# Two-layer attention and expert kernel: in the first attention layer each batch is routed in a chunk of its own instead of two batches at a time

**Trace summary.** How to read it: one execution, slowest core, us unless ns; L and a number is a source line. 1 busy time by engine, 2 the same in 40 slices (tenths; PEclk the granted TensorE clock), 3 DMA queues, 4 the chain that set the end, 5 groups by cost and what they waited for, 6 DMA issues and landing times. The chain is left out here.

```text
span 1373.0 us, 26781 instructions
## 1 busy us (share of the span) xinstructions
PE 1076.2 (78%) x7619; PEld 700.7 (51%) x7619; DVE 798.0 (58%) x2801; ACT 547.1 (40%) x1316; POOL 643.7 (47%) x807
## 2 busy tenths in 40 slices
PE   5269889989989867499769962787877269999993
PEld 4136656656656544366556641344444236666662
DVE  2266687887787745244334434567776635555554
ACT  2116555556555546144334430333334123333331
POOL 2323326566565663376546654344664722232221
PEclk9999999999999978799979985568678579999997
DMA  7977554564554131444554433543211111111115
GB/s 169 219 208 162 125 108 101 122 151 108 122 145 114 66 97 56 136 124 125 147 131 120 123 100 116 150 143 98 78 56 44 59 41 43 41 40 45 41 41 194
DMA packets 136876, 147.79 MB, mean 108 GB/s; under 512 B 23552, under 2 KB 122048, under 8 KB 134880
## 3 DMA queue, kind: packets, MB, share of 16 engines
q1 hardware_dynamic: 120608, 111.90, 32.7%
q0 software_dynamic: 16128, 34.18, 7.4%
HBM read 74.30 MB, written 64.24 MB: 101 GB/s over the span
## 5 line engine op out<-in xcount | busy, mean ns | idle before, releaser
L884 POOL DMA_INDIRECT y_dram<-region x159 | 153.0, 962 | 106.6 <-ACT region L1087 74.4
L1051 ACT ACTIVATE region<-bank 128x512 f32<-128x512 f32 x256 | 139.0, 594 | 38.0 <-PE bank L1818 37.3
L871 POOL DMA_INDIRECT xs_dram<-region,slot_no x128 | 124.8, 975 | 60.6 <-issue 36.9
L929 POOL DMA_INDIRECT y_dram<-region,meta_i x71 | 68.2, 960 | 180.1 <-ACT region L1180 177.0
L1377 DVE TENSOR_REDUCE nmax<-bank 128x2 f32<-128x512 f32 x128 | 87.9, 687 | 50.5 <-PE bank L1791 48.5
L1721 DVE COPY region<-bank 128x512 f32<-128x512 f32 x71 | 49.1, 692 | 81.7 <-PE bank L2163 81.7
L2153 PEld LDWEIGHTS bank<-region 128*128 128x128 f32 x568 | 68.8, 191 | 34.2 <-issue 34.2
L2153 PE MATMUL bank<-region 128*128 x568 | 82.0, 287 | 0.9 <-DVE region L1721 0.9
L1624 DVE TENSOR_REDUCE nmax<-bank 128x8 f32<-128x512 f32 x64 | 44.1, 691 | 63.3 <-PE bank L2030 62.4
L2177 PE MATMUL bank<-region 128*128 x142 | 74.5, 607 | 1.1 <-ACT region L1164 1.1
L1790 PE MATMUL bank<-region 96*128 96x512 bf16 x128 | 52.0, 406 | 28.2 <-DMA region<-own_k_scr 21.4
(11 more groups left out here) (338 smaller groups left out, 2845.4 us busy)
## 6 DMA issues: line engine op xcount, KB each, us to landing
region<-xs_dram SPq DMA_DIRECT2D x160, 102.0 KB
region<-own_q_scr SPq DMA_DIRECT2D x16, 768.0 KB
region<-kc_scr SPq DMA_DIRECT2D x2, 3072.0 KB, 17.1
own_q_scr<-q_parts SPq DMA_DIRECT2D x32, 192.0 KB, 2.8
region<-own_k_scr SPq DMA_DIRECT2D x32, 192.0 KB
region<-q_parts SPq DMA_DIRECT2D x96, 64.0 KB, 2.3
region<-xs_dram SPq DMA_DIRECT2D x71, 68.0 KB
own_q_scr<-q_parts SPq DMA_DIRECT2D x32, 128.0 KB, 2.8
```

Of the source, the lines that this page charges most:

```text
L871: pool.indirect_dma_start(out=xs0_dram, out_offset=where, in_=xr[:, i % RING, :], in_offset=None)\
L884: pool.indirect_dma_start(out=y0_dram, out_offset=where, in_=tile_y0[:, i % NBUF0, :], in_offset=None)\
L929: pool.indirect_dma_start(out=y_dram, out_offset=where, in_=tile_y[:, q, :], in_offset=None)\
L1051: act.activation(PR_OWN[u % 4][:, i, :], tr_ps[i][:, :], ACT.Exp, scale=SCALE).then_inc(O.probs[i], 1)
```

**Old kernel.**

| | value |
|---|---|
| time, median of 3 runs | 1380.64 us (1377.46 to 1386.01) |
| time of the profiled execution | 1374.68 us |
| its span | 1373.0 us |
| PE (TensorE matmul) busy | 1076.2 us, 78% |
| DVE (VectorE) busy | 798.0 us, 58% |
| ACT (ScalarE) busy | 547.1 us, 40% |
| POOL (GpSimd) busy | 643.7 us, 47% |
| maxima of the scores, first and last start | 72.5 us and 465.3 us |
| counting products for the six pairs start at | 195.4, 247.5, 299.4, 351.0, 403.8, 453.4 us |

**Computes.**

```python
x = x + L0_xattn(layernorm(x), ctx)      # self attention (causal) plus cross attention, 16 heads of 8
x = x + L0_ffn(layernorm(x))             # 32 experts, 4 for each token, plus a shared expert
x = x + L1_xattn(layernorm(x), ctx)
x = x + L1_ffn(layernorm(x))             # 8 experts, 2 for each token

# inside L0_ffn: the route of each token
scores = sigmoid(tokens @ router_weight.T)
sfc = scores + router_bias
group_scores = top_k(sfc.reshape(T, 4, 8), 2)[0].sum(-1)     # 4 groups of 8 experts
# the best 2 groups stay, the others become 0, then the best 4 experts are taken
topk_w = scores[topk_idx] / (sum + 1e-20) * 2.5
```

**Change tried.** The list of chunks becomes sixteen single batches. Everything else follows from this list: `place0_parts` puts each chunk's nine parts at f = b + 4, so that the steps from 4 on each hold parts of a chunk, and `small_route` works on two tiles of 128 tokens (nt = 2) instead of four. The "FK" use of the shared bank comes once for each batch. The last four chunks are as before.

```diff
 OWN_FIRST, OWN_LAST = -1, B + 3
-CHUNKS0 = [(b, b + 1) for b in range(0, B - 4, 2)] + [(b,) for b in range(B - 4, B)]
+CHUNKS0 = [(b,) for b in range(B)]
```

**Predicted.** TensorE was taken to bound the first attention stage's twelve steps with pairs, VectorE following closely. A loss of 6 us, chosen between 18 us more and 9 us less and not summed from terms, gave 1386.6 us, range 1374 to 1398.

**Effect.** The kernel now needs 0.82% more time.

With every batch routed by itself the kernel takes 1390.33 us (median of 15 runs, 1381.61 to 1395.49); the kernel before, on the same chips, 1378.66 us (median of 15, 1372.11 to 1386.01). The ratio is 1.0082, with a 95% interval of 1.0061 to 1.0104. So it is slower by 11.3 us by the ratio (8.4 to 14.3 us by the interval) and by 11.7 us between the medians.

A forecast was written before the change was run, and what follows sets the result against it.

The forecast's parts named there:

- The wait for the choice of experts keeps its sum: First attention stage, TensorE: two waits of 0.6 us replace one of 1.2 us, so their sum is unchanged.
- The added VectorE time: First attention stage: 0.15 us lost on each of some 19 operations, 2.8 us per former pair, 17 us over six.
- How VectorE's time becomes time of the step: First attention stage: VectorE rises to 46 us in 52 us, 88% everywhere, the share of the heavy window.
- The even load as the other side: First attention stage: smoothing removes the backlog, TensorE never waits for maxima, 1372 us; faster by over 1%: 0.05.
- The size: First attention stage: 6 us slower, a third of the way up to halfway between even and the worst.
- a loss of 18 us: First attention stage: every step like the heavy one (TensorE busy 86%), a pair 55.1 us, 18 us more over six.
- a gain of 9 us: First attention stage: every step like the light one (96%) plus both waits, a pair 50.5 us, 9 us less.

**Why the time came out as it did, and what of the prediction held.**

The main cause of the slowdown is the fixed cost of the routing's small VectorE operations, paid once for each chunk in the units in which TensorE waits for VectorE. At full clock two steps of the first attention layer with one routed pair took 23.6 and 28.1 us, two steps with a single batch each 26.6 and 26.6 us, so 1.5 us more. When the pairs were left in their places and only their operations were done twice, once on each half, the kernel took 1397.5 us against 1372.2 us (1.2 to 2.3% more), with no more time of VectorE held beside GpSimd than before (3.8 against 4.0 us in two steps): the operations' number costs more there than the whole change did. That it costs where TensorE waits rests on the waits themselves and on one removal: four operations fewer behind the last of these waits changed nothing.

The prediction was 1386.6 us, between 1374 and 1398, with 73% on a change within 1%. Measured were 1390.33 us and a ratio of 1.0082. Point by point:

- **The wait for the choice of experts keeps its sum.** TensorE's wait for it, before it counts the chosen tokens, was to go from one of 1.2 us to two of 0.6 us. It went to two of 0.66 us, 1.3 us together. This held.
- **The added VectorE time** was set at 2.8 us for each pair: 0.15 us lost on each of 19 operations, from narrow and wide durations. Measured in two steps it rose from 42.85 to 49.29 us, by 6.4 us. This term was mis-sized by more than half. The added operations were 23 for each pair and not 19. The narrow durations were right (553 ns for the reciprocal, 224 ns for the key product), but VectorE's operations beside those with which GpSimd cuts queries and keys into bf16 parts were held until those ended: the addition of group scores took 876 ns, and 171 ns at least. Such held time rose from 4.0 to 6.7 us in two steps. The error did little harm to the forecast, because these holds are not the main thing that separates the kernels. With GpSimd's operations shortened in both, the change still cost 11.9 us between the medians (a part of that at half clock), and TensorE's idle time in two steps still rose, from 3.8 to 5.2 us. With the routing operations moved away from the cuts, held time fell to 3.2 us and the kernel got no faster (1395.4 us against 1372.2 us of the kernel before, with half clock in nearly every step).
- **How VectorE's time becomes time of the step.** The prediction took VectorE's share, 88% in every step, as what slows TensorE. The step that failed here is this one: a share says nothing of place. VectorE was busy for 93% of a step (24.65 of 26.6 us), and with four small operations fewer, behind the product with which TensorE counts the chosen tokens, the step stayed at 26.6 us. What grew is TensorE's wait for the maxima of the scores, around the routing operations that lead up to that product, from 0.7 to 1.4 us in two steps; it comes once for each chunk, nearly the same for half the columns. TensorE's idle time in two steps rose from 4.6 to 5.6 us, gaps over 0.1 us summed from the trace, and its busy time from 47.1 to 47.5 us, with the same number of matmuls; why its busy time rose is open.
- **The even load as the other side.** The prediction gave 1372 us if the even load made TensorE's waits for the maxima vanish. They grew. But evenness seems worth something: two steps with single batches took 53.2 us, two steps with the halved operations of a pair bunched in one of them 55.8 us, a small part of that at half clock.
- **The size.** 6 us were forecast, 11.3 us measured. The 6 us were a choice between a loss of 18 us and a gain of 9 us and not the sum of the terms above, and both bounds came from windows of 26 us that were not cut at the steps; that the time fell into the range owes something to its width. From the fourth step's end to that of step 14 the kernel before took 260.5 us and the changed one 266.2 us at full clock and 268.5 us in its first profile, so 5.7 to 8.0 us. The kernel before had itself four short stretches at half clock in these steps; at full clock they would take five times 51.7, 258.5 us, and the change would cost 7.7 us there. The sixth pair's two steps, up to the start of the last maxima, took 46.0 us and then 46.6 us in both profiles.

The rest of the 11.3 us is not settled. The fourth step took 4.3 and 4.5 us more in the two profiles of the changed kernel, with 10.2 us at half clock, before the first routing operation. The kernel with pairs and each operation done twice lost there too (30.0 us), and the changed kernel without the four operations did not (25.0 us), so this seems to come with TensorE's wait for a transfer and not with the routing. From the first to the last scatter of expert results, where no instruction differs, the kernel before took 238.9 us and the changed one 244.4 and 243.9 us. The other profiles had 235.3 and 236.8 us with pairs (each operation done twice; GpSimd's operations shortened) and 239.1, 238.9 and 245.8 us with single batches (routing moved; GpSimd's operations shortened; four operations less). So the pairs lie lower in all eight profiles, 235.3 to 238.9 us against 238.9 to 245.8 us, but the spread within either group is as large as what parts them. Short stretches at half clock and waits for transfers come at other places there in each run. Whether the change lengthens this stage stays open.

A cost that follows from columns alone would have made halves free. The Trainium skill's page "VectorE: DVE Perf Modes", section "The TRN2 errata — SBUF-src ops pay a fixed extra latency per instruction", gives (N + 151)/0.96 ns for an fp32 addition of two tensors, measured at 512 and 2048 columns. Carried over to the key product, a multiplication of two tensors, that is an estimate of 224 ns for 64 columns and 291 ns for 128. The trace agrees: 224 and 292 ns.

**What to carry to other kernels.**

Before splitting a chain of small operations, price each operation at both widths and ask how many of them stand ahead of an engine that waits; in this kernel that number, and not the engine's busy share, told what a step pays for each chunk. Cut the windows at the pipeline's own step boundaries: here windows of equal length hid that the light step took 23.6 us and the heavy one 28.1 us. And where a step's load alternates, test count and placing apart; here the count cost, and the placing seems to have given some back.

**What the hardware showed beside this.**

VectorE operations of 8 to 64 columns took up to 1.17 us beside a GpSimd operation on 512 columns and ended with it. Without GpSimd's long operations the cast that had taken 1.17 us took 216 ns, and the kernel with pairs was 0.5% faster (0.9923 to 0.9975). TensorE's clock fell from 2.4 to 1.2 GHz after short waits, but not after each: with single batches and shortened cuts it fell in eight steps and cost 1.4 us each time (27.3 against 25.9 us), while the changed kernel, with longer idle time of TensorE in a step (2.8 against 2.6 us, gaps over 0.1 us), kept full clock in ten of the same ten steps (the fifth to the fourteenth) in one profile and in eight in the other.
